# Transposing the maxima in the middle of a group, and the latent projection ahead of Q

## The edit

Only the lists change; no instruction is added or taken away. In each group M and MM (transpose, copy and move of the maxima) move from just after the first B words to a place between B2 and B5. In the prologue they move behind two more S words. In group 0 the latent projection C moves from behind Q0 and S8 to between OT and S7, ahead of Q0; K0 stays behind S9.

```diff
--- before.py
+++ after.py
@@ -72,22 +72,22 @@
 
 
 ORDER = [
-    "LX B0 S0 B1 B2 PV1 PV2 B3 S1 M MM V0 LR V1 S2 S3 S4 LD XS B4 "
-    "PV0 B5 B6 OT S5 S6 B7 S7 B8 Q0 QL0 QS0 S8 C XB B9 S9 K0 LW KL0 KS0",
-    "B0 S0 B1 B2 S1 YT0 PV1 PV2 M MM YT1 LD S2 B3 S3 B4 OT S4 B5 "
+    "LX B0 S0 B1 B2 PV1 PV2 B3 S1 V0 LR V1 S2 S3 S4 LD XS B4 M MM "
+    "PV0 B5 B6 OT S5 S6 B7 C S7 B8 Q0 QL0 QS0 S8 XB B9 S9 K0 LW KL0 KS0",
+    "B0 S0 B1 B2 S1 YT0 PV1 PV2 YT1 S2 B3 S3 B4 M MM LD OT S4 B5 "
     "B6 PV0 S5 B7 S6 B8 S7 B9 S8 S9 WO0 WO1 ST LW",
-    "B0 B1 PV1 PV2 M MM B2 RV S0 S1 B3 LD OT LN Q1 QL1 B4 S2 B5 QS1 K1 KL1 S3 S4 PV0 "
+    "B0 B1 PV1 PV2 B2 RV S0 S1 B3 LD OT LN Q1 QL1 B4 S2 M MM B5 QS1 K1 KL1 S3 S4 PV0 "
     "S5 KS1 B6 S6 LW B7 XN0 XN1 B8 S7 B9 S8 R0 S9 R1",
-    "B0 M B1 MM PV1 PV2 S0 B2 S1 B3 RK LD OT S2 S3 LW SC0 B4 B5 PV0 B6 B7 S4 S5 S6 S7 B8 SC1 B9 S8 SC2 S9 SC3",
+    "B0 B1 PV1 PV2 S0 B2 S1 B3 RK M MM LD OT S2 S3 LW SC0 B4 B5 PV0 B6 B7 S4 S5 S6 S7 B8 SC1 B9 S8 SC2 S9 SC3",
 ]
 
 
 ORDER_LAST = [
-    "S0 S1 B0 B1 M S2 B2 PV1 PV2 B3 MM V0 LR LD V1 S3 B4 OT PV0 S4 "
+    "S0 S1 B0 B1 S2 B2 PV1 PV2 B3 V0 LR LD V1 S3 M MM B4 OT PV0 S4 "
     "XB YT0 S5 B5 YT1 B6 B7 S6 B8 S7 B9 S8 S9 WO0 WO1 ST LW",
-    "B0 B1 M B2 S0 MM DW B3 S1 PV1 PV2 RV S2 S3 LN B4 S4 B5 PV0 OT "
+    "B0 B1 B2 S0 DW B3 S1 PV1 PV2 RV M MM S2 S3 LN B4 S4 B5 PV0 OT "
     "S5 B6 S6 B7 B8 XN0 XN1 S7 S8 S9 LW B9 R0 R1",
-    "B0 M B1 B2 MM DW PV1 PV2 B3 RK B4 OT B5 SC0 B6 SC1 B7 SC2 B8 PV0 LW B9 SC3",
+    "B0 B1 B2 M MM DW PV1 PV2 B3 RK B4 OT B5 SC0 B6 SC1 B7 SC2 B8 PV0 LW B9 SC3",
     "LW TE B0 B1 LT PV1 PV2 DW B2 B3 OT B4 B5 PV0 B6 B7 B8 B9",
 ]
 OF_BEFORE = ("LR", "XB", "YT", "WO", "ST", "RV", "LN", "XN", "R", "RK", "SC")
@@ -116,7 +116,7 @@
 WEIGHT_ORDER = (1, 0, 2, 3, 4)
 DIRECT = 2
 PROLOGUE = (items("W1 W0 XS W2 C Q0 QL0 DQ0 K0 KL0 W3 Q1 QL1 DQ1 K1 KL1 DK0 DK1 W4 V0 V1 QS1 KS1 PL2", -3)
-            + items("S0 S1 S2 S3 S4 S5 S6 S7 S8 S9", -2) + items("S0 S1 M MM PL3 S2 S3 S4 S5 S6 S7 S8 S9", -1))
+            + items("S0 S1 S2 S3 S4 S5 S6 S7 S8 S9", -2) + items("S0 S1 S2 S3 M MM PL3 S4 S5 S6 S7 S8 S9", -1))
 
 
 EPILOGUE = items("PV1 PV2 F00 OT LR DW XB F10 YT0 YT1 F01 WO0 WO1 ST F11 RV LN F21 F02 "
```

## What the kernel has to compute

```python
# x: (4, 512, 256)
q = x @ Wq
c_latent = x @ Wc
k, v = c_latent @ Wk, c_latent @ Wv
scores = jnp.einsum('bhqd,bhkd->bhqk', q, k) * scale          # 16 heads
attn = jax.nn.softmax(jnp.where(causal, scores, min), axis=-1)
y = jnp.einsum('bhqk,bhkd->bhqd', attn, v)
x = layernorm(x + (y @ Wo + bo))
route = sigmoid(x @ router_w);  e = argmax(route)             # one of 8 experts
h = silu(x @ gate_w[e]) * (x @ up_w[e])
x = layernorm(x + (h @ down_w[e]) * max(route))
```

## Baseline

| | |
|---|---|
| median of 3 runs | 411.54 us (411.13 to 416.93) |
| the profiled execution, its time | 414.39 us |
| its span in the trace | 412.6 us |
| TensorE busy | 360.5 us (87%) |
| VectorE busy | 257.0 us (62%) |
| ScalarE busy | 170.7 us (41%) |
| GpSimd busy | 140.6 us (34%) |
| chain that ended last, TensorE's share | 65% |

### One profiled run, no edit

The page is one execution under the profiler, slowest core; times in us unless marked ns, Lnnn a source line. Parts: engine busy times, 40 slices in busy tenths (PEclk is TensorE's granted clock), DMA queues, the critical chain, the costliest instruction groups (busy, mean ns, idle before and its releaser), DMA issues.

```text
span 412.6 us, 8400 instructions
## 1 busy us (share of the span) xinstructions
PE 360.5 (87%) x2290; PEld 218.6 (53%) x2291; DVE 257.0 (62%) x705; ACT 170.7 (41%) x329; POOL 140.6 (34%) x196
## 2 busy tenths in 40 slices
PE   1687897799898998999899967998899999999991
PEld 1554454356475565655365523774556566665651
DVE  5589684676998869986759670558533444343441
ACT  2212573466646676563564654252122221222220
POOL 2220530324533465250541262134512333233323
PEclk9978998999999999995899896999999999999998
DMA  5267157654656855567164348113211111111100
GB/s 158 76 224 212 50 160 211 196 181 131 202 143 209 257 167 178 154 192 212 59 179 136 124 153 274 33 27 132 88 53 33 42 45 37 42 47 39 35 2 0
DMA packets 37967, 50.47 MB, mean 122 GB/s; under 512 B 5424, under 2 KB 29107, under 8 KB 37939
## 3 DMA queue, kind: packets, MB, share of 16 engines
q1 hardware_dynamic: 34496, 44.68, 35.9%
q0 software_dynamic: 1872, 4.22, 2.9%
q10 hardware_dynamic: 1571, 1.23, 1.0%
HBM read 31.88 MB, written 17.33 MB: 119 GB/s over the span
## 4 chain that ended last, share of the span: by engine, by line
PE 65%; DVE 12%; issue 5%; DMA 5%; POOL 4%; ACT 4%; SPq 2%; POOLq 0%; DVEq 0%; ACTq 0%
PE pa L574 20%; PE pb L574 8%; PE pv L725 8%; PE pa L555 7%; PE pb L692 6%; PE pa L661 5%; PE pb L585 2%; DVE rest L1048 2%; DVE row_max L1078 2%; PE pa L663 2%; DMA x_in<-x_turned_dram 2%; SPq L447 2%; PE pa L732 1%; ACT probs L880 1%; POOL part L1238 1%
## 5 line engine op out<-in xcount | busy, mean ns | idle before, releaser
L880 ACT ACTIVATE probs<-pb 128x512 f32<-128x512 f32 x160 | 89.9, 596 | 47.8 <-PE pb L692 46.3
L1214 POOL TENSOR_SCALAR_AFFINE_SELECT probs<-probs 128x512 f32<-128x512 f32 x64 | 39.6, 636 | 97.1 <-ACT probs L880 97.0
L661 PE MATMUL pa<-down 96*128 96x256 bf16 (+3 forms) x256 | 67.9, 322 | 5.4 <-DMA down<-qk_stacks 2.9
L692 PE MATMUL pb<-down 99*128 99x512 bf16 (+3 forms) x256 | 60.4, 312 | 5.5 <-ACT probs L880 4.7
L663 PE MATMUL pa<-causal,ident_b 128*128 128x128 bf16 x256 | 51.1, 231 | 0.0
L725 PE MATMUL pv<-probs,vv 128*32 128x256 f32 (+3 forms) x512 | 45.9, 481 | 3.4 <-POOL probs L1214 3.4
L1228 POOL DMA_INDIRECT out_dram<-probs,zi x23 | 25.1, 1090 | 69.1 <-DVE probs L974 67.5
L574 PE MATMUL pa<-gate,probs 128*128 x92 | 45.4, 618 | 2.1 <-ACT probs L834 1.7
L949 DVE TENSOR_TENSOR probs<-pa,probs 128x512 f32<-128x512 f32 x23 | 15.9, 690 | 47.2 <-PE pa L574 42.1
L574 PE MATMUL pb<-down,probs 128*128 x184 | 43.8, 381 | 1.5 <-ACT probs L840 1.5
L1074 DVE TENSOR_REDUCE row_max<-pa 128x1 f32<-128x384 f32 x64 | 35.2, 550 | 14.2 <-PE pa L663 14.1
(11 more groups left out here) (148 smaller groups left out, 503.4 us busy)
## 6 DMA issues: line engine op xcount, KB each, us to landing
qk_stacks<-part SPq DMA_DIRECT2D x84, 128.0 KB, 2.1
down<-qk_stacks SPq DMA_DIRECT2D x28, 384.0 KB, 4.9
gate<-L_ffn_gate_w_dram SPq DMA_DIRECT2D x8, 512.0 KB, 3.9
up<-L_ffn_up_w_dram SPq DMA_DIRECT2D x8, 512.0 KB, 6.2
down<-L_ffn_down_w_dram SPq DMA_DIRECT2D x8, 512.0 KB, 5.0
xs<-expert_rows SPq DMA_DIRECT2D x23, 129.0 KB, 2.1
x_in<-x_turned_dram SPq DMA_DIRECT2D x4, 512.0 KB, 6.7
xr<-L_attn_x_dram SPq DMA_DIRECT2D x4, 512.0 KB, 3.7
```

Source lines behind the costliest of these rows:

```text
L661: nc.tensor.matmul(dst[:, 0:w], q_stack[0:KS, hh_, qt * P:w], k_stack[0:KS, hh_, 0:w], start=True, stop=False)
L692: return nc.tensor.matmul(pb[:, u % 2, col:col + w], k_stack[0:KM, hh_, kt * P:(kt + 1) * P], q_stack[0:KM, hh_, kt * P:T], start=True, st ...
L880: nc.scalar.activation(probs[:, u, :], pb[:, u % 2, :], ACT.Exp, scale=SCORE_SCALE)\
L1214: return g_.affine_select(out=view, in_=view, pattern=[[0, k] for k in blocks] + [[1, P]], compare_op=ALU.is_ge, fill=0.0, base=0, channel ...
```

## Measured

Change in run time: +1.1%.

| | before | after |
|---|---|---|
| median of 12 runs each | 412.75 us | 414.68 us |
| range | 410.6 to 416.93 us | 411.04 to 419.08 us |
| ratio, with its 95% interval | | 1.0114 (1.0065 to 1.0163) |

The change made the kernel slower by 1.1%, where about 1% less was forecast. TensorE's granted clock is lowered for some stretches, which differ from execution to execution (from 148 to 203 us its mean was 0.91 in the profile before and 1.00 in the one after, 1.00 being 2.4 GHz). The ratios leave disturbed executions out, so they can differ from the ratio of the medians.

A forecast was written before the change was run, and what follows sets the result against it. TensorE was taken to bound the four bodies, its idle time being winnable. Gains of 7.8 us at most, less 3 for the first body and 1 for returning waits, gave about 4 us, so 407.7 us, range 404.0 to 411.3 us.

The forecast's parts named there:

- K's wait for the latent: TensorE's wait before K until the latent is split, three waits: should vanish and win 2.8 us.
- The waits of M: TensorE's waits at M for VectorE's finished maxima: of 6.6 us, 2.4 and 2.6 us won, 1.6 us in the prologue little.
- The 2.6 us in the first body: One wait of M for the maxima in the first body, booked as 2.6 us of gain.
- The first body: Body where C now precedes Q0 and the load of x comes later: claimed to give back about 3 us.
- a later Q0: First body: Q0 starts later by C's length, about 1.6 us, and by S and B words, an estimated 0.7 us.
- a later load of x: Prologue: M's bank must be read first, delaying the load of x behind it by an estimated 0.7 us.
- The way to the other side: Later loads of stacks and x stall TensorE 2.5 us more in each of three bodies, waits return for banks: about 415 us.

## Looking back

### Why the prediction was wrong

The main cause of the slowdown is the latent projection ahead of Q0. With that alone the kernel took 1.010 of the time before (1.0049 to 1.0157); with the maxima moved alone it took 0.989 (0.9828 to 0.9954). And most of that loss is won back by keeping VectorE and GpSimd out of each other's way at the end of group 0: with the whole change in place, but the bias addition on GpSimd moved ahead of the projection, the kernel took 0.992 (0.9882 to 0.9957) instead of 1.011. Span times mean granted clock, a measure that counts a stretch at the lower clock as half its length, went from 389.2 us before to 392.3 us after the change, and back to 389.5 us with the bias addition moved. With the projection alone it was 393.4 us, and 389.8 us with the addition moved as well.

**K's wait for the latent, the time that K's projection waits until the latent is split, was booked as 2.8 us of gain.** This is the step that failed. The wait did vanish, but the sum held only that wait and the delay of the first body, and nothing for what the new order does to VectorE and GpSimd, which walk through the same list. In each loop body VectorE now stands idle for two copies of ScalarE, 1.17 + 0.70 us instead of 0.86 us, and its negation of the maxima, 0.17 us when alone, starts together with GpSimd's addition of the bias (2.19 us) and ends with it, 2.18 us later; before, it had started when that addition was a third done, and took 1.45 us. The subtraction for K0 comes 1.85 us later in the body than before. GpSimd's mask stands behind the same addition, and at the start of the next group TensorE waits 1.05 us for it, 0.58 us for the subtraction, and more for the maxima. A loop body took 54.90 us instead of 53.48 us.

The Trainium skill has this collision: "SBUF — State Buffer", section "Who interferes with whom", says that VectorE and GpSimd share a pair of ports, that certain VectorE instructions need it, tensor_scalar in a two-port mode and those with two inputs in SBUF, and that in such a mode whoever issues first has the pair for the whole instruction while the other waits. The trace agrees: the negation, a tensor_scalar, ended at 110.53 us, the addition at 110.50 us. No run shows in which mode the negation ran. Which share of the loss is the port and which the place of the mask behind the addition was not measured apart, since moving the addition mends both; that the subtraction at 111.53 us would have held TensorE even with an earlier mask is read from the order in the trace and was not tried.

The collision is not new with the change, either: the negation and the step behind it took 1.45 + 0.55 us before, 2.18 + 0.55 us after, and 0.62 + 0.17 us with the addition moved. So the move also takes away what was there before, and that makes up for the longer idle time, which stayed (1.17 + 0.69 us); the subtraction then came 13.84 us into the body, 13.95 us in the kernel before. That the move would not have won as much in the kernel before is therefore shown in part only. With the maxima moved and the projection left behind Q0 it won nothing (389.6 us, the kernel before beside it 388.4 us), but there the addition ran into another VectorE instruction, a cast that took 1.08 us instead of 0.43 us.

**The waits of M, the transposition of the maxima, were booked as 2.4 + 2.6 us of gain, as if they simply fell out.** They did go, but they had hidden the loads of the stacks. In the whole span M's waits fell from 6.6 to 1.0 us and those for the stacks rose from 2.9 to 8.1 us; with the maxima alone, to 8.0 us. The 2.6 us in the first body is the plainest case: TensorE got to the next body 2.2 us earlier (at 87.85 instead of 90.02 us) and waited there 3.48 us for the stacks; in the 4 us from 91 us on its granted clock was 0.57, before 1.00. So the trade is even, and span times clock shows the same: 389.5 us with the maxima alone, 389.2 us before. That kernel was nevertheless 1.1% faster, in line with its mean clock of 0.959 instead of 0.947. It has only four executions, and with the bias addition moved as well the maxima alone had a clock of 0.950 and took 0.994; whether the fewer waits keep the clock up, or these executions were lucky, stays open.

**The first body was to lose about 3 us**, 2.3 us by a later Q0 and 0.7 us by a later load of x. The first term was right in kind and size: the spill of Q0 came 2.2 us later (50.27 instead of 48.04 us), and with the projection alone the loop's first V projection started 2.5 us later (95.90 instead of 93.42 us). The second is not shown: the load of x did start 0.74 us later, but 0.80 us later with the projection alone too, where the maxima had not moved.

**The way to the other side was named as later loads that stall TensorE in every body, with 415 us.** The time came out there, 414.68 us, but that is luck: the loads alone do not explain it, since the maxima alone had the same stalls without the loss. They can be mended, though: with the stack loads put ahead of the maxima in the queue, and the maxima of group 2 back ahead of the spills, the whole change took 0.991 (0.9875 to 0.9943) and 389.9 us of span times clock, with its long loop bodies of 54.57 and 54.92 us and the collision in them unchanged. So the end of group 0 sets the change apart from the kernel before, and it is not the only place where the loss can be won back. How much the two cures give together was not tried.

### What to carry to other kernels

When one list orders the work of all engines, moving a word for TensorE's sake moves it on every engine; look there at what it now runs beside, and what stands behind it, before booking its wait as gained. A wait removed ahead of a load that is itself late is only moved to the load: follow the chain to the next DMA before adding it to the sum. And a small VectorE instruction beside a long GpSimd one can take the length of the long one.

### What the runs showed of the hardware

An instruction of VectorE on 16 elements per partition took 0.17 to 0.27 us in 14 of its 16 executions in the trace before, and 1.45 and 1.58 us in the loop's bodies, where GpSimd's 2.19 us addition ran beside it; after the change it took 2.18 us there. In every trace in which it was so drawn out it ended within 0.05 us of the GpSimd instruction. A longer instruction was drawn out as well, a cast of 512 elements per partition between two tiles in SBUF: with the maxima alone and the bias addition earlier it took 1.08 us instead of 0.43 us. A maximum over 512 columns in PSUM was not: beside the same addition it took 0.68 us (at 104.21 us in the trace before), as its 64 executions do on average.

TensorE's clock made up much of the spread. With the projection alone the loop's first body took 58.26 us, where with the whole change 54.90 us were seen at a clock of 1.00: after 5 us in which TensorE was busy for 3.03 us, the granted clock of the next 7 us was 0.52, most of them at 1.2 GHz instead of 2.4. The Trainium skill, "TensorE: Matmul & The Clock Gate", section "HAM oscillation — how this bites in real kernels", says that idle gaps in TensorE's work bring the lower clock back. This trace agrees, but a stretch nearly as idle (3.36 us busy of 5) was followed by the full clock in the profile after the change, so single profiles of this kernel can't tell what an idle gap costs.
